# Early-fusion block: one matmul shape for the quantiser, decays on ScalarE, projections moved ahead of a norm and between batches

## The edit

- **Scan**: for 13 of the 16 iterations (all but n = 0, 1, 8) the decays are six ACT instructions of 128 x 141 (L1008 after) in place of one of POOL, issued two iterations ahead. The multiplication of outw by norm_w moves into POOL's iteration 12, and its load waits on a semaphore of its own.
- **Norm**: direction 0 is projected without its scale, tiles 0 to 3 at the end of the scan and 4 to 8 behind the sums of squares (out_project0); DVE applies rs in its evacuation. Direction 1 follows with the evacuation on ACT (out_project1, normed). add_squares(0) moves from iteration 12 to behind the last skip. The squares of direction 1 are no longer added on DVE: PE accumulates the three blocks, 27 matmuls in place of 9. The squares come in two column ranges. DVE's quantisation of the weights moves behind BIL.
- **Quantiser**: q1t, q2t and UQ are padded with zeros by POOL so that all matmuls of both products have 128 rows and 128 weight columns. The q1 transposes go into four banks without a wait, and are copied in four instructions in place of twelve. DVE writes the second half of UQ. POOL applies the preceding layer norm to tiles 0 to 5.
- **Attention**: the out projection of tiles 0 to 6 is issued inside iterations 6, 7 and 8; two tiles are left after the loop. DVE adds and takes the statistics as they come. The transfer of the shared expert's weights waits for the last values in place of the last apply.

```diff
+        BY_POOL = (0, 1, 8)
...
                 if n < len(ITS):
-                    decays(n)
...
+                if n == 12:
+                    pool.wait_ge(S["ld_inw"], 16 * 9)
+                    for k in range(2 * KD):
+                        pool.tensor_scalar(outw[:, k, :], outw[:, k, :], normw[:, k:k + 1], 1.0, ALU.mult, ALU.mult).then_inc(S["outw_scaled"], 1)
...
+                if t % 3 == 0:
+                    pool.wait_ge(S["rstd_ready"], t // 3 + 1)
+                pool.tensor_scalar(X[:, t, :], H[:, t, :], mv[:, t, 0:1], rstd[:, t:t + 1], ALU.subtract, ALU.mult).then_inc(ln_x, 1)
+            pool.wait_ge(S["ln2_var"], TT)
...
+            def decays(n):
+
+                d, b = ITS[n]
+                at = RD + DTC(d, b, 0)
+                for h in range(NH):
+                    c = at + h * NB
+                    ins = nc.scalar.activation(W[:, n % 2, h, :], step_t, ACT.Copy, scale=dts[:, c:c + 1])
+                ins.then_inc(S["w_act"], 1)
 
...
+                if n + 2 < len(ITS) and n + 2 not in BY_POOL:
+                    decays(n + 2)
...
-            for c in range(2):
-                n = DA if c == 0 else DB
-                act.wait_ge(S["q_clip"], c + 1)
-                nc.scalar.activation(UQ[0:n, c, :], UR[0:n, c, :], ACT.Identity, bias=qs[0:n, 62:63]).then_inc(S["q_ui"], 1)
-            for k in range(KH):
-                act.wait_ge(S["q1_turned"], k + 1)
-                nc.scalar.copy(q1t[0:DB, 1, k * P:(k + 1) * P], bank[4 + k % 2][0:DB, 0:P]).then_inc(S["q1_low"], 1)
+            act.wait_ge(S["q_clip"], 1)
+            nc.scalar.activation(UQ[:, 0, :], UR[:, 0, :], ACT.Identity, bias=qs[:, 62:63]).then_inc(S["q_ui"], 1)
+            act.wait_ge(S["padded"], 6)
+            for u in range(2):
+                act.wait_ge(S["q1_turned"], 3 * (u + 1))
+                nc.scalar.copy(q1t[0:DB, 1, 3 * u * P:3 * (u + 1) * P], bank[4 + u][0:DB, 0:3 * P]).then_inc(S["q1_out"], 1)
...
+
+            def out_project0(t):
+
+                if t == 0:
+                    pe.wait_ge(S["outw_scaled"], 2 * KD)
+                o = bank[OP_BANK[t]][0:rows(t), (t % 2) * D:(t % 2 + 1) * D]
+                for k in range(KD):
+                    last = mm(o, CV[:, k, t * P:t * P + rows(t)], outw[:, k, :], start=k == 0, stop=k == KD - 1)
+                last.then_inc(S["op_ready"], 1)
...
+                if n >= 14:
+                    out_project0(n - 14)
...
+            for t in (2, 3):
+                out_project0(t)
+            pe.wait_ge(S["gm_ready"], len(ITS))
+            pe.wait_ge(S["sq_added"], 1)
+            for t in range(TT):
+                mm(bank[7][0:rows(t), 2 * t:2 * t + 1], SQ[:, 0, t * P:t * P + rows(t)], ones[:, 0:1], start=True, stop=True)
+            pe.wait_ge(S["sq_ready"], 3 * KD)
+            for t in range(TT):
+                for k in range(KD):
+                    last = mm(bank[7][0:rows(t), 2 * t + 1:2 * t + 2], SQ[:, KD + k, t * P:t * P + rows(t)], ones[:, 0:1],
+                              start=k == 0, stop=k == KD - 1)
             last.then_inc(S["ss_ready"], 1)
-            pe.wait_ge(S["outw_scaled"], 2 * KD)
-            for t in range(TT):
...
             for k in range(KH):
-                if k >= 2:
-                    pe.wait_ge(S["q1_out"], k - 1)
-                    pe.wait_ge(S["q1_low"], k - 1)
-                elif k == 0:
-                    pe.wait_ge(S["q2_out"], KH)
-                mm(bank[6 + k % 2][:, 0:P], q1[:, k, 0:DA], identb[:, :], start=True, stop=True)
-                mm(bank[4 + k % 2][0:DB, 0:P], q1[:, k, DA:D], identb[:, :], start=True, stop=True).then_inc(S["q1_turned"], 1)
-            pe.wait_ge(S["q1_out"], KH)
-            pe.wait_ge(S["q1_low"], KH)
+                at = k % 3 * P
+                mm(bank[6 + k // 3][:, at:at + P], q1[:, k, 0:DA], identb[:, :], start=True, stop=True)
+                mm(bank[4 + k // 3][0:DB, at:at + P], q1[:, k, DA:D], identb[:, :], start=True, stop=True).then_inc(S["q1_turned"], 1)
+            pe.wait_ge(S["q1_out"], 4)
             pe.wait_ge(S["q_ui"], 2)
             for n in range(3 * KH):
...
                     pe.wait_ge(S["hg_ready"], n - 3)
                 mm(bank[n % 4][:, 0:CH], q1t[:, 0, m * P:(m + 1) * P], UQ[:, 0, c * CH:(c + 1) * CH], start=True, stop=False)
-                mm(bank[n % 4][:, 0:CH], q1t[0:DB, 1, m * P:(m + 1) * P], UQ[0:DB, 1, c * CH:(c + 1) * CH],
...
                 for n in range(6):
                     c, m = divmod(n, 2)
-                    r = DA if m == 0 else DB
...
 
+            def out_project(t):
+
+                pe.wait_ge(S["av_out"], 2 * ((t * P + rows(t) - 1) // L + 1))
+                if t < 6:
+                    pe.wait_ge(S["proj_out"], FIRST_OUT + t - 1)
+                elif t == 6:
+                    pe.wait_ge(S["h_att"], 5)
+                o = bank[OUT_BANK[t]][0:rows(t), 0:D]
+                for k in range(KH):
+                    last = mm(o, OA[:, k, t * P:t * P + rows(t)], awo[:, k, :], start=k == 0, stop=k == KH - 1)
+                last.then_inc(S["wo_mm"], 1)
...
                     query_key(c, range(half, half + 3))
+                if i >= 6:
...
+                if i == NB:
+                    out_project(6)
                 if i:
                     apply(i - 1)
...
+            out_project(7)
+            out_project(8)
...
-                if n == 12:
-                    add_squares(0)
...
-            for k in range(KH):
-                dve.wait_ge(S["q1_turned"], k + 1)
-                v.tensor_copy(q1t[:, 0, k * P:(k + 1) * P], bank[6 + k % 2][:, 0:P]).then_inc(S["q1_out"], 1)
+            dve.wait_ge(S["q_clip"], 2)
+            dve.wait_ge(S["padded"], 6)
+            v.tensor_scalar(UQ[0:DB, 1, :], UR[0:DB, 1, :], -ROUNDER, None, ALU.add).then_inc(S["q_ui"], 1)
+            for u in range(2):
+                dve.wait_ge(S["q1_turned"], 3 * (u + 1))
+                v.tensor_copy(q1t[:, 0, 3 * u * P:3 * (u + 1) * P], bank[6 + u][:, 0:3 * P]).then_inc(S["q1_out"], 1)
...
```

More of the change, by code:

```diff
@@ L437, in build @@
         TAIL = slice(L - 32, L)
+        BY_POOL = (0, 1, 8)
+        made_by = lambda n: (S["w_made"], 2 + BY_POOL.index(n)) if n in BY_POOL else (S["w_act"], 1 + sum(k not in BY_POOL for k in range(n)))
+        OP_BANK = (3, 3, 0, 0, 1, 1, 2, 2, 4)
+        TURN_BANK = ((3, 0, 1), (2, 4, 7), (3, 0, 1))
         HEADS = lambda d, u: slice(d * NH * 2 + u, d * NH * 2 + u + NH * 2 - 1, 2)
@@ L1023, in _ @@
                     at = k * T + g * CM
-                    nc.scalar.copy(BIH[:, at:at + n], bank[4 + k][:, 0:n]).then_inc(S["bi_act"], 1)
-            act.wait_ge(S["ld_ffw"], 80)
+                    nc.scalar.copy(BIH[:, at:at + n], bank[TURN_BANK[g][k]][:, 0:n]).then_inc(S["bi_act"], 1)
+            for t in range(6):
+                normed(t)
+            leads(0)
+            for t in range(6, TT):
+                normed(t)
+            leads(1)
+            leads(2)
+            act.wait_ge(S["ld_ffw"], 64)
             for k in range(3 * KH):
@@ L1444, in _ @@
+            last.then_inc(S["ss_ready"], 1)
+            pe.wait_ge(S["dtx_ready"], XUSE(len(ITS)))
+            for t in range(4, TT):
+                out_project0(t)
+            pe.wait_ge(S["yz_ready"], len(ITS))
+            for t in range(6):
+                out_project1(t)
+            turn_normed(0)
+            for t in range(6, TT):
+                out_project1(t)
+            turn_normed(1)
+            turn_normed(2)
             pe.wait_ge(S["bi_dve"], 9)
@@ L1661, in _ @@
                     scores(i + 1, 0)
+                if i == NB:
+                    out_project(6)
                 if i:
                     apply(i - 1)
-            pe.wait_ge(S["av_out"], 2 * NB)
-            for t in range(TT):
-                if t >= 4:
-                    pe.wait_ge(S["h_att"], t - 3)
-                o = bank[t % 4][0:rows(t), 0:D]
-                for k in range(KH):
-                    last = mm(o, OA[:, k, t * P:t * P + rows(t)], awo[:, k, :], start=k == 0, stop=k == KH - 1)
-                last.then_inc(S["wo_mm"], 1)
+            out_project(7)
+            out_project(8)
             turn(3, XK[0])
@@ L1762, in ln @@
             def ln(k):
-                for t in range(TT):
+                for t in range(TT if k < 3 else 0):
                     st.add(v.bn_stats(stats[:, t, :], H[:, t, :]))
@@ L2294, in _ @@
                     sums(i, 2)
-            dve.wait_ge(S["const_ready"], 21)
-            for t in range(TT):
-                dve.wait_ge(S["wo_mm"], t + 1)
-                v.tensor_tensor(H[0:rows(t), t, :], H[0:rows(t), t, :], bank[t % 4][0:rows(t), 0:D], ALU.add).then_inc(S["h_att"], 1)
+            for t in range(6):
+                out_stats(t)
+            for t in range(6, TT):
+                out_added(t)
+                out_stats(t)
             dve.wait_ge(S["h_att"], TT)
```

162 lines of the change are left out of this document (91 added, 71 removed).

## The program it belongs to

```
dt = softplus(zxbcdt[..., -6:] + dt_bias)            # scan; 6 heads
h  = h * exp(dt*A) + (dt*x) B ;  y = h C + D*x
yz = y * silu(z)
yz = yz * rsqrt(mean(yz*yz, -1) + 1e-5) * norm_w ;  bi = yz @ out_w
h  = gelu(gelu(concat(fo, bo) @ ffn_w1) @ ffn_w2) ;  x = layernorm(x + h)
hq = fq_act_sym(gelu(fq_act_asym(x/cs) @ fq_weight(w1*cs).T + b1))   # quantiser
x  = fq_act_asym(hq @ fq_weight(w2).T + b2)
x  = softmax(q k.T / 8) v @ w_o + b_o                # 12 heads of 64, per batch
out = shared expert(x) + top-2 of 8 routed experts(x)
```

## Where the time went without the edit

| | us |
|---|---|
| median of 3 runs | 817.29 (816.0 to 817.53) |
| the profiled execution | 814.4 |
| its span, first to last instruction | 812.2 |

### One profiled run, no edit

One profiled execution on the slowest core, in us unless ns is written; L12 is line 12 of the kernel. 1 busy time (PEld: TensorE's weight loads), 2 busy tenths in 40 slices (PEclk: granted clock), 3 DMA queues, 4 the chain that ended last, 5 costly groups with the idle time before them and its releaser, 6 DMA issues.

```text
span 812.2 us, 13209 instructions
## 1 busy us (share of the span) xinstructions
PE 655.9 (81%) x4834; PEld 569.6 (70%) x4834; DVE 502.1 (62%) x1280; ACT 355.1 (44%) x779; POOL 290.8 (36%) x288
## 2 busy tenths in 40 slices
PE   2349898988699638738899978799499999999994
PEld 2239665658698512217788867788399999999993
DVE  2278797886202875482887783447158687777851
ACT  0028744414342437324556643052035556555641
POOL 3632676754010205002333241302720345544533
PEclk9759997887799855558999999969789999999998
DMA  7800000233000392020000001002363577778733
GB/s 210 189 30 5 2 1 3 86 91 85 1 1 1 87 271 66 0 107 5 1 4 6 4 5 65 15 1 83 112 233 126 158 234 197 231 234 235 204 92 63
DMA packets 37062, 71.98 MB, mean 89 GB/s; under 512 B 6937, under 2 KB 27636, under 8 KB 34662
## 3 DMA queue, kind: packets, MB, share of 16 engines
q0 software_dynamic: 12528, 46.81, 19.9%
q1 hardware_dynamic: 24470, 24.33, 11.0%
HBM read 60.94 MB, written 10.67 MB: 88 GB/s over the span
## 4 chain that ended last, share of the span: by engine, by line
PE 56%; DVE 13%; ACT 5%; issue 4%; another core or an unknown queue 1%; DMA 1%; POOL 1%; POOLq 0%; SPq 0%; DVEq 0%; ACTq 0%
PE bank L1742 9%; PE bank L1709 4%; PE bank L1712 3%; PE bank L1713 3%; PE bank L1711 3%; PE bank L1710 3%; PE bank L1428 2%; PE bank L1670 2%; PE bank L1510 2%; PE bank L1580 2%; PE bank L1623 1%; PE bank L1455 1%; PE bank L1319 1%; DVE amx L2252 1%
## 5 line engine op out<-in xcount | busy, mean ns | idle before, releaser
L2309 DVE TENSOR_SCALAR big<-bank 128x256 f32<-128x256 f32 (+1 forms) x126 | 52.1, 414 | 64.2 <-PE bank L1713 45.1
L1215 ACT ACTIVATE big<-bank 128x256 f32<-128x256 f32 (+1 forms) x126 | 47.7, 380 | 61.9 <-PE bank L1713 44.1
L790 POOL TENSOR_TENSOR big<-big,arc 128x423 f32<-128x423 f32 (+1 forms) x48 | 37.8, 816 | 74.6 <-DVE arc L2272 74.6
L823 POOL DMA_INDIRECT total<-big,goal x32 | 54.1, 1691 | 23.3 <-ACT big L1205 14.4
L1709 PE MATMUL bank<-x_lead,w_lead 128*128 128x256 f32 x192 | 56.4, 294 | 0.0
L1712 PE MATMUL bank<-x_both,w_lead 128*128 128x256 f32 x192 | 54.5, 284 | 0.0
L1713 PE MATMUL bank<-x_both,w_rest 128*128 128x256 f32 x192 | 54.2, 282 | 0.0
L1711 PE MATMUL bank<-x_lead,w_rest 128*128 128x256 f32 x192 | 54.1, 282 | 0.0
L1710 PE MATMUL bank<-x_rest,w_lead 128*128 128x256 f32 x192 | 53.9, 280 | 0.0
L2320 DVE SCALAR_TENSOR_TENSOR big<-big 128x256 f32<-128x256 f32 (+1 forms) x126 | 50.0, 409 | 0.0
L1189 ACT CAST w_lead<-wreg 128x512 fp32r<-128x512 f32 x66 | 40.9, 620 | 12.1 <-PE bank L1713 11.2
(11 more groups left out here) (510 smaller groups left out, 2016.0 us busy)
## 6 DMA issues: line engine op xcount, KB each, us to landing
x_slots<-creg SPq DMA_DIRECT2D x2, 1552.0 KB, 21.7
big<-x_slots SPq DMA_DIRECT2D x16, 194.0 KB
big<-in_patches SPq DMA_DIRECT2D x1, 1536.0 KB, 7.9
areg<-in_e_gate_up SPq DMA_DIRECT2D x1, 1536.0 KB, 6.5
shared_lead<-in_e_gate_up POOLq DMA_DIRECT2D x1, 1536.0 KB, 7.0
wreg<-in_ffn_w SPq DMA_DIRECT2D x1, 1152.0 KB
ffw_lead<-in_ffn_w POOLq DMA_DIRECT2D x1, 1152.0 KB, 5.9
out<-total SPq DMA_DIRECT2D x2, 423.0 KB
```

The costliest lines, as they stand in the source:

```text
L823: pool.indirect_dma_start(out=total, in_=YS[:, j % 2, q * D:(q + 1) * D], in_offset=None, out_offset=bass.IndirectOffsetOnAxis(ap=goal[:, ...
L1215: nc.scalar.activation(GS[:, n % 3, 0:w], bank[2 * (n % 2)][:, 0:w], ACT.Silu).then_inc(S["g_silu"], 1)
L2309: v.tensor_scalar(UM[:, n % 3, 0:w], bank[2 * (n % 2) + 1][:, 0:w], 10.0, -10.0, ALU.min, ALU.max).then_inc(S["u_clip"], 1)
```

## Expected

DVE was taken to bound the early scan and PE the steady scan, with serial stages behind. Scan and norm -10.3, quantiser -11.9, attention -9.6 sum to -31.8: 814.4 to 782.6 profiled, plus 2.9 for the median, 785; range 775 to 799.

## Timing with the edit

Faster: a run takes 3.4% less time than it did.

| | median us | lowest to highest | runs |
|---|---|---|---|
| before | 817.41 | 816.0 to 818.73 | 4 |
| after | 789.58 | 787.03 to 791.49 | 4 |

The ratio is 0.966, 95% interval 0.9625 to 0.969: 27.8 us faster. 785.0 was forecast, 775 to 799. A stage runs from a landmark to the next: DVE's first product of the scan (L1926, L2001 after), the end of PE's last back, and the first matmuls of FFN1, of product 1, of product 2 and of the values.

A forecast was written before the change was run, and what follows sets the result against it.

The forecast's parts named there:

- Product 1: Quantiser: with one matmul shape the gelus set the pace at 0.625 us, 12.5 against 16.13 us: -3.6.
- The tail behind the scan: Last back to FFN1: -4.3 us, what is left of the projections' -6.8; sums taken as two thirds slow.
- The decays: Scan: moving decays from POOL to ACT speeds DVE, -3.5 us; ACT at 0.42 a decay caps it at 3.6.
- The end of the scan's -2.5: Last skip ends about 2.5 us earlier, since add_squares(0) no longer holds DVE up and back(15) runs at full clock.
- The scaling's price of 0: Scaling outw in POOL's iteration 12 costs nothing: it delays gates nobody waits for until the scan's end.
- Product 2: Quantiser: 31 matmuls that take 13.71 us get closer spacing with one shape and perhaps a faster clock: -6.0 us.
- the transposes: Quantiser: with four banks PE no longer waits 2.41 us for a copy between q1's transposes: -2.3 us.
- the attention: Seven of nine projection tiles fill PE's idle in iterations 6 to 8, -7.4, and DVE's statistics -2.2: -9.6 us together.
- Rival 1: Quantiser: weight loads stay behind the matmul despite equal shapes, -2.3 in place of -11.9, so 795; chance 0.17.
- Rival 2: Sums slow throughout (-4.1 for -6.8) and attention tiles meet waits (-6 for -9.6), so 792; chance 0.11.
- Rival 3: Clock stays up and idle takes all tiles: projections -12.0, product 2 -6.9, attention -11.7, so 777; chance 0.11.
- marks: Signs expected in the profile, among them FFN1 at 211, loads busy through both products and clock 1.00 in product 2.

The follow-up runs named there:

- e10_rests_on_dve: Kernel after with POOL's four subtractions for the attention's weights moved to DVE, three in product 2 and one ahead of the clip; 783.23 us.
- e4_squares_on_dve: Kernel after with direction 1's squares added on DVE again, 9 instead of 27 matmuls for its sums; 782.05 us, ratio 0.9575.
- e11_all_three: Kernel after with subtractions and direction 1's square additions on DVE, and direction 0's last five projection tiles ahead of the sums; 769.16 us, ratio 0.941.
- e1: Kernel after with POOL's four subtractions and a memset moved behind the quantiser's last all-reduce; 782.45 us, ratio 0.9574.
- e3_shapes_back: Kernel after with both quantiser products' matmuls in their old shapes, zeros and all else kept; 792.73 us, ratio 0.9705.
- e6_decays_alone: Kernel before with only the scan's decays moved to ACT; 809.35 us, ratio 0.9916.
- e7_norm_alone: Kernel before with only the output projection ahead of its norm and the squares that go with it; 814.6 us, ratio 0.9993.

## Review

### Why the prediction was right, and where it was not

The time lay in the range and 4.6 us above the figure, with the sum's two large errors (3.1 us each) on one side and a smaller one (2) on the other. That they partly cancel is luck. Between the profiled executions 31.8 us were forecast and 22.8 came.

**Product 1 was the step that failed** (-3.6 forecast, -0.5 measured). Its working held: the gelus run at 0.57 us each, and product 1's part up to the maximum became 4.7 us shorter. But the step took product 2 to wait for the gelus. It waits for POOL's all-reduce, which POOL's own work and an idle time of 5.7 us set: that work starts with product 1's first pair and ends in the all-reduce 16.7 us later (17.1 before), however fast the other pairs are. The trace of before already showed it, in rows of DVE's and POOL's timelines that I had not read:

```profile
323.90 0.17 DVE L2174 TENSOR_REDUCE qs<-ham 128x1 f32<-128x18 f32 x1
...
325.33 0.38 POOL L766 PARTITION_ALL_REDUCE qs<-qs  x1 [6.04 <-issue]
```

DVE's maximum had ended at 324.07, 1.26 us earlier: POOL was the last already, and nothing could be won by making product 1 alone faster. I had read PE and ACT in this stage. With POOL freed, e10_rests_on_dve takes 15.2 us there, 5.5 less than after.

**The tail behind the scan** (-4.3 forecast, -1.2 measured) is three mis-sized terms: the wait for the additions is 3.5 us instead of 2.7, since the second one took 2.04 beside ACT's squares and POOL's gate (itself 2.05 instead of 0.98); the sums took 13.75 instead of 13.1 (two thirds slow was a good choice); and from the sums to FFN1 it is 21.6 instead of 20.0, since the first 30 projections ran at 0.25 us until the clock was up, and the last wait is 2.48 instead of 2.06. e4_squares_on_dve and e11_all_three bear it out: with fewer sums the stage falls by 7.2 us, with the tiles in front as well by 11.3.

**The decays** were too small by 2 us and so made up for part of it. In kernels with the same scan (e1, e3, e4, e10) the scan takes 79.3 to 79.5 us, -8.2 to -8.4 and not -6.0. The step had ACT at its limit with 0.42 us a decay; it is 0.32, six in 1.93, so the cap of 3.6 us did not hold, and the stretch that DVE bounds gave 5.5. Taps and MM did not fall all the way: six of nine taps took 1.38 us and eight of ten MM 1.04, the other taps 1.87 to 1.93 and the other MM 1.37 and 2.12, so the means are 1.58 and 1.22 in e6_decays_alone and in after alike. In the profiled execution of after 2 us of it are hidden: PE's clock was at 0.76 between 92 and 106 us, against 0.88 in the kernel before, and at 0.50 between 138 and 141, against 1.00 in e10_rests_on_dve; and the scan had started 1.9 us later. Why these differ between executions of the same code stays open. The end of the scan's -2.5 held in the whole (-2.7 over its last four backs), but not for the one reason given: e7_norm_alone has -2.5 there without the decays, and e6_decays_alone -1.8 with add_squares(0) still in iteration 12, so the two overlap. The scaling's price of 0 held too, though e7_norm_alone shows that it hangs on the decays' part.

**Product 2, the transposes and the attention** held: -5.4, -2.0 and -9.3 against -6.0, -2.3 and -9.6. (The attention's 17.82 - 6.0 - 4.0 is 7.8 and not 7.9, which changes nothing.) Rival 1 fell, by e3_shapes_back. Rival 2's -4.1 for the end of the scan and the tail was nearly met (-2.7 and -1.2), but not by its sums, which were to take 15.7 us and took 13.75; its waits in the attention did not come. Rival 3's clock did not stay up.

Of what I had named as marks, FFN1 at 211 was missed in this execution (216.0) and nearly met in others (211.7 in e3_shapes_back and e10_rests_on_dve). Two more were missed: the clock in product 2 was 0.66 and not 1.00, and the loads were not busy through both products but for 3.87 of 12.23 and 4.02 of 7.68 us. The busy time of the loads was the wrong sign: product 1's 36 loads take 3.71 us before and 3.87 after, with the gap and without it. The matmuls' spacing is what shows the gap.

### What to carry to other kernels

A stage gains from a faster engine only down to the next engine's chain: before costing an edit, write down when each input of the next stage is ready, the small reductions on POOL among them, and take the latest. On POOL, keep tensor operations away from all-reduces that someone waits for; 5.7 to 7 us stood at each change of kind that no longer wait covered, and another engine with an idle gap is a better place. Before work is moved, see what its new place is beside: behind the all-reduces it slowed DVE. Put long matmuls ahead of a run of one-column ones rather than behind it (e11_all_three, where the run also starts without a wait: which of the two kept the clock is not shown), and do the run's additions elsewhere if an engine is idle.
